# One Silu activation each for x and z in a selective-scan layer, with two activation tables loaded in turn

## The edit

- x: the three activations, the clamp and the product are replaced by one Silu of 128x1024 in place (`act_x_silu`), in tile 3.
- z: the copies z0 and z1 out of PSUM become Silu activations; three activations over z, the clamp on DVE and POOL's product in each tile go.
- Silu is in another table set than Exp and Ln. So ACT loads the set of Silu in tile 3 and the set of Exp and Ln behind h at the end of tile 3: two loads for each of 15 groups, and two in the prologue.
- Between the two loads ACT may take no Exp or Ln. For that the decay rows of tile 3 are made ahead of the scores on PE and their exponential ahead of the first load on ACT; z moves from tile 2 to tile 3 and c2, c3 from tile 3 to tile 2; the small `act_ln2` steps move to tile 0 of the next group.
- DVE scans "a" at the end of tile 2 instead of the start of tile 3, and both norms' statistics go from tile 0 to tile 3 of the group before.
- In the prologue the scale of the first norm of group 1, and its statistics on DVE, come ahead of z and x.

```diff
-            for step, when in zip(steps, ((g, 1), (g, 2), (g + 1, 0), (g + 1, 0), (g + 1, 1), (g, 3), (g + 1, 1),
+            for step, when in zip(steps, ((g, 1), (g, 2), (g, 3), (g + 1, 0), (g + 1, 1), (g, 3), (g + 1, 1),
...
-    LATE = [["x0", "x1"], ["b0", "b1"], ["z0", "z1", "a"], ["c2", "c3"]]
+    LATE = [["x0", "x1"], ["b0", "b1"], ["c2", "c3", "a"], ["z0", "z1"]]
...
-            SE.activation(zt[par][:, n, :], fr.bank(key)[:], ACT.Copy).then_inc(z_ready.sem, 1)
+            SE.activation(zt[par][:, n, :], fr.bank(key)[:], ACT.Silu).then_inc(z_ready.sem, 1)
...
-    def act_x_sigmoid(act, f, par, step):
-        xsig = xraw[:, par, :, 0:GT]
-
-        if step == 0:
-            act.wait_ge(conv_step.sem, conv_step.of(f))
-            SE.activation(xsig, xt[par][:], ACT.Exp, scale=-1.0).then_inc(xsig_step.sem, 1)
...
+    def act_x_silu(act, f, par):
+        act.wait_ge(conv_step.sem, conv_step.of(f))
+        SE.activation(xt[par][:], xt[par][:], ACT.Silu).then_inc(xt_ready.sem, 1)
...
-            if step == NB * KC:
-                dve.wait_ge(conv_step.sem, conv_step.of(f, NB * KC))
-                DVE.tensor_scalar(xt[par][:], xt[par][:], SILU_MIN, None, ALU.max).then_inc(conv_step.sem, 1)
-                continue
...
-        if key == "zheld":
-
-            dve.wait_ge(zsig_step.sem, zsig_step.of(f, 1))
-            DVE.tensor_scalar(zsig[par][:], zsig[par][:], EXP_MAX, None, ALU.min).then_inc(zheld.sem, 1)
-        if key == "xt":
-            dve.wait_ge(xsig_step.sem, xsig_step.of(f))
-            DVE.tensor_tensor(xt[par][:], xraw[:, par, :, 0:GT], xt[par][:], ALU.mult).then_inc(xt_ready.sem, 1)
...
-            pl.wait_ge(zsig_step.sem, zsig_step.of(g))
-        apart(pl, t)
-        PL.tensor_tensor(zt[par][:, :, col(i)], zsig[par][:, :, col(i)], zt[par][:, :, col(i)], ALU.mult
-                         ).then_inc(zt_ready.sem, 1)
-        pl.wait_ge(zt_ready.sem, zt_ready.of(t))
+            pl.wait_ge(z_ready.sem, z_ready.of(g))
...
-        if f is not None and i:
+        if f is not None and i in (1, 2):
             for key in SOON[i]:
                 pe_front(pe, f, fu, fr, key)
+        if i == TG - 1:
+            if f is not None:
+                pe_front(pe, f, fu, fr, "c0")
+            pe_decay_rows(pe, t, i, par)
+            if f is not None:
+                pe_front(pe, f, fu, fr, "c1")
         pe_scores(pe, t, i, g, par)
         pe_turns(pe, t, i, g, par, fr)
+        if i < TG - 1:
+            pe_decay_rows(pe, t, i, par)
         if f is not None:
...
-        if f is not None and i == 3:
-            act_x_sigmoid(act, f, fu, 2)
+        if i == TG - 1:
+            act_decay_rows(act, t)
+            if f is not None:
+                act.preload_act_table_set("silu_and_others")
+                act_x_silu(act, f, fu)
         if f is not None and i:
             for key in SOON[i]:
                 act_front(act, f, fu, fr, key)
         if not begin:
             act_square(act, t - 1, 1 - tp)
+        if i == 0 and due(g - 2):
+            act_ln2(act, g - 2, 0)
         act_turned(act, t, i, tp, fr)
-        if i == 0:
-            act_z_sigmoid(act, g, par, 2)
+        if i < TG - 1:
+            act_decay_rows(act, t)
+        if i == 0 and due(g - 2):
+            act_ln2(act, g - 2, 1)
         if f is not None and i == 1:
             act_softplus(act, f, 0)
-        if f is not None and i == 3:
-            act_z_sigmoid(act, f, fu, 0)
         if f is not None:
             for key in LATE[i]:
                 act_front(act, f, fu, fr, key)
-        if f is not None and i == 2:
-            act_x_sigmoid(act, f, fu, 0)
...
-        if i == 3 and due(g - 1):
-            act_ln2(act, g - 1, 0)
-        if f is not None and i == 2:
-            act_x_sigmoid(act, f, fu, 1)
         if i == 3 and norm:
             act_h(act, g + 2, par, dyn)
-        if f is not None and i == 3:
-            act_z_sigmoid(act, f, fu, 1)
-        if i == 3 and due(g - 1):
-            act_ln2(act, g - 1, 1)
+        if i == 3:
+            if f is not None:
+                act.preload_act_table_set("natural_log_exp_and_others")
+            else:
+                for step in range(2):
+                    act_ln2(act, g - 1, step)
...
-            dve_conv(dve, f, fu, range(5, 9))
+            dve_conv(dve, f, fu, range(5, NB * KC))
         if f is not None and i == 3:
-            dve_front(dve, f, fu, fr, "a")
             dve_front(dve, f, fu, fr, "c1")
         dve_scores(dve, t, tp)
-        if i == 0 and norm:
-            dve_stats(dve, g + 2, dyn)
+        if i == 0 and g == 0:
+            dve_stats(dve, 2, static)
...
-            dve_front(dve, f, fu, fr, "zheld")
-            dve_front(dve, f, fu, fr, "xt")
+            if g + 3 < GROUPS:
+                dve_stats(dve, g + 3, dyn)
...
+        if f is not None and i == 2:
+            dve_front(dve, f, fu, fr, "a")
...
         act_softplus(act, 0, 1)
-        for key in ("b1", "b2", "b3", "z0", "z1"):
+        for key in ("b1", "b2", "b3"):
             act_front(act, 0, 0, fr, key)
-        act_z_sigmoid(act, 0, 0, 0)
-        act_x_sigmoid(act, 0, 0, 0)
-        act_front(act, 0, 0, fr, "c0")
-        act_x_sigmoid(act, 0, 0, 1)
-        act_front(act, 0, 0, fr, "c2")
-        act_x_sigmoid(act, 0, 0, 2)
-        act_front(act, 0, 0, fr, "c3")
         act.wait_ge(loaded_second, 16)
         act_ln1_scale(act, 1)
+        act.preload_act_table_set("silu_and_others")
+        for key in ("z0", "z1", "c2", "c3", "c0"):
+            act_front(act, 0, 0, fr, key)
+        act_x_silu(act, 0, 0)
         act_h(act, 1, 1, static)
-        act_z_sigmoid(act, 0, 0, 1)
+        act.preload_act_table_set("natural_log_exp_and_others")
```

More of the change, by code:

```diff
@@ L32 @@
 RMS_EPS = float(np.finfo(np.float32).eps)
-SILU_MIN = -44.0
-EXP_MAX = float(np.exp(np.float32(-SILU_MIN)))
 NE, FH = 8, 256
@@ L267, in attention @@
     xraw = sb("xraw", [P, 2, NB, KC - 1 + GT])
-    zsig = [sb("zsig0", [P, NB, GT]), m_flat[:, NH * P:].rearrange("p (n l) -> p n l", n=NB)]
     wraw, wf = m_flat[:, 0:PROJ], mg_flat[:, 0:WCOLS]
@@ L310, in attention @@
     hist_ready = sig("conv_history_ready")
-    conv_step = sig("conv_steps", NB * KC + 1)
-    xsig_step = sig("x_sigmoid_steps", 3)
+    conv_step = sig("conv_steps", NB * KC)
     xt_ready = sig("xt_ready")
@@ L376, in attention @@
     SOON = [["h"], ["dt0", "dt1"], ["b2", "b3"], ["c0", "c1"]]
-    LATE = [["x0", "x1"], ["b0", "b1"], ["z0", "z1", "a"], ["c2", "c3"]]
+    LATE = [["x0", "x1"], ["b0", "b1"], ["c2", "c3", "a"], ["z0", "z1"]]
     FRONT = [SOON[i] + LATE[i] for i in range(TG)]
-    FIRST = ["h", "x0", "x1", "dt0", "dt1", "b0", "b1", "a", "b2", "b3", "z0", "z1", "c0", "c1", "c2", "c3"]
+    FIRST = ["h", "x0", "x1", "dt0", "dt1", "b0", "b1", "a", "b2", "b3", "z0", "z1", "c2", "c3", "c0", "c1"]
     def fr_uses(f, g):
@@ L386, in fr_uses @@
                    "b3": (bt_ready, 4), "z0": (z_ready, 1), "z1": (z_ready, 2), "a": (scan_ready, 1),
-                   "c0": (cta_ready, 1), "c1": (ctd_ready, 1), "c2": (cta_ready, 2), "c3": (cta_ready, 3)}
+                   "c2": (cta_ready, 1), "c3": (cta_ready, 2), "c0": (cta_ready, 3), "c1": (ctd_ready, 1)}
         def made(key):
@@ L759, in act_front @@
                 act.wait_ge(cleared.sem, CLEARED + 1)
-            if key == "c0" and due(f - 2):
+            if key == "c2" and due(f - 2):
                 act.wait_ge(yy_done.sem, yy_done.of((f - 2) * TG + TG - 1))
@@ L776, in act_softplus @@
             SE.activation(dta[:], dta[:], ACT.Ln, bias=1.0).then_inc(dta_ready.sem, 1)
-    def act_x_sigmoid(act, f, par, step):
-        xsig = xraw[:, par, :, 0:GT]
-        if step == 0:
-            act.wait_ge(conv_step.sem, conv_step.of(f))
-            SE.activation(xsig, xt[par][:], ACT.Exp, scale=-1.0).then_inc(xsig_step.sem, 1)
-        if step == 1:
-            act.wait_ge(xsig_step.sem, xsig_step.of(f, 1))
-            SE.activation(xsig, xsig, ACT.Ln, bias=1.0).then_inc(xsig_step.sem, 1)
-        if step == 2:
-            act.wait_ge(xsig_step.sem, xsig_step.of(f, 2))
-            SE.activation(xsig, xsig, ACT.Exp, scale=-1.0).then_inc(xsig_step.sem, 1)
-    def act_z_sigmoid(act, f, par, step):
-        if step == 0:
-            act.wait_ge(z_ready.sem, z_ready.of(f))
-            if due(f - 2):
-                act.wait_ge(zt_ready.sem, zt_ready.of((f - 2) * TG + TG - 1))
-            SE.activation(zsig[par][:], zt[par][:], ACT.Exp, scale=-1.0).then_inc(zsig_step.sem, 1)
-        if step == 1:
-            act.wait_ge(zheld.sem, zheld.of(f))
-            SE.activation(zsig[par][:], zsig[par][:], ACT.Ln, bias=1.0).then_inc(zsig_step.sem, 1)
-        if step == 2:
-            act.wait_ge(zsig_step.sem, zsig_step.of(f, 2))
-            SE.activation(zsig[par][:], zsig[par][:], ACT.Exp, scale=-1.0).then_inc(zsig_step.sem, 1)
+    def act_x_silu(act, f, par):
+        act.wait_ge(conv_step.sem, conv_step.of(f))
```

(8 more changed lines are left out.)

7 lines of the change are left out of this document (removed).

## What the kernel has to compute

```python
proj = rmsnorm(layernorm(x)) @ w_in_proj             # 128 -> z 256, x 256, B 512, C 512, dt 8
x = silu(conv(x) + conv_b)                           # causal convolution, 4 taps
dt = softplus(dt_raw @ w_dt + b_dt)
y = ssd_scan(x, mean(dt), B, C, A_log) + x * D       # decays M = exp(lcs_l - lcs_i), state from chunk to chunk
y = rmsnorm(y * silu(z), w_norm_out)
x = x0 + layernorm(residual + y @ w_out_proj)
x = x + layernorm(experts(layernorm(x)))             # top 2 of 8
```

## Baseline

| | us |
|---|---|
| median of 3 runs | 900.22 |
| lowest and highest run | 895.56, 902.69 |
| the profiled execution | 898.79 |
| its span, from the first to the last instruction | 896.1 |

### Profiler output for the unedited kernel

One profiled execution on the slowest core, in us unless ns is written; L12 is line 12 of the kernel. 1 busy time (PEld: TensorE's weight loads), 2 busy tenths in 40 slices (PEclk: granted clock), 3 DMA queues, 4 the chain that ended last, 5 costly groups with the idle time before them and its releaser, 6 DMA issues.

```text
span 896.1 us, 24952 instructions
## 1 busy us (share of the span) xinstructions
PE 787.5 (88%) x7882; PEld 679.0 (76%) x7882; DVE 736.2 (82%) x2282; ACT 659.9 (74%) x1623; POOL 524.1 (58%) x974
## 2 busy tenths in 40 slices
PE   4599999889989899998989999987979799999990
PEld 2488788777777777777777777776768699999990
DVE  5687888998989889898989988888867778888880
ACT  4688888787877778787777877775458577877871
POOL 6153354364656556465655646563565887777785
PEclk9899999999999999999999999999779999999995
DMA  6200000010102112030112000000245476666640
GB/s 191 45 2 6 5 4 17 2 36 10 45 11 59 29 53 79 13 93 14 25 36 74 13 9 11 11 12 9 58 124 146 117 204 182 180 182 186 184 110 0
DMA packets 61324, 57.96 MB, mean 65 GB/s; under 512 B 17863, under 2 KB 45021, under 8 KB 61195
## 3 DMA queue, kind: packets, MB, share of 16 engines
q1 hardware_dynamic: 56235, 47.80, 20.7%
q0 software_dynamic: 4960, 8.58, 2.8%
HBM read 44.14 MB, written 19.99 MB: 72 GB/s over the span
## 4 chain that ended last, share of the span: by engine, by line
PE 27%; DVE 26%; issue 20%; POOL 13%; ACT 8%; DMA 2%; SPq 1%; POOLq 1%; DVEq 0%; ACTq 0%
POOL out_dram L2296 6%; DVE xt L828 5%; PE bank L916 5%; POOL moe_y L2291 4%; DVE mg L1083 4%; PE bank L714 3%; PE bank L988 2%; PE bank L716 2%; PE bank L715 2%; PE bank L903 2%; DVE ob L1139 2%; DVE y L1098 2%; DVE state L1113 2%; ACT h L681 2%; PE bank L934 2%
## 5 line engine op out<-in xcount | busy, mean ns | idle before, releaser
L1074 POOL TENSOR_TENSOR y<-y,zt 128x256 f32<-128x256 f32 x64 | 46.8, 731 | 176.5 <-DVE y L1101 91.3
L1000 ACT ACTIVATE m<-bank 128x512 f32<-128x512 f32 x128 | 69.3, 596 | 67.9 <-PE bank L903 67.9
L714 PE MATMUL bank<-thi,whi 128*128 128x512 f32 x224 | 97.9, 437 | 19.5 <-DVE cs L852 15.9
L2203 PE MATMUL bank<-moe_w,moe_hid 128*128 x728 | 107.0, 277 | 0.0
L2296 POOL DMA_INDIRECT out_dram<-moe_y,moe_token x91 | 91.3, 1003 | 19.6 <-issue 10.7
L2166 PE MATMUL bank<-moe_h_turned,moe_w_now 128*128 128x128 f32 x728 | 99.3, 281 | 0.5 <-DMA moe_w_now<-pair_weights 0.5
L2203 PEld LDWEIGHTS bank<-moe_w,moe_hid 128*128 128x128 f32 x728 | 96.4, 193 | 0.0
L1083 DVE TENSOR_TENSOR mg<-bank,m 128x512 f32<-128x512 f32 x128 | 82.2, 684 | 13.8 <-PE bank L916 13.3
L2166 PEld LDWEIGHTS bank<-moe_h_turned,moe_w_now 128*128 128x128 f32 x728 | 90.8, 196 | 1.4 <-issue 1.4
L715 PE MATMUL bank<-tlo,whi 128*128 128x512 f32 x224 | 90.4, 404 | 0.0
L716 PE MATMUL bank<-thi,wlo 128*128 128x512 f32 x224 | 90.4, 404 | 0.0
(11 more groups left out here) (259 smaller groups left out, 2302.3 us busy)
## 6 DMA issues: line engine op xcount, KB each, us to landing
moe_w_now<-pair_weights SPq DMA_DIRECT2D x91, 259.0 KB, 2.8
moe_block_in<-pair_rows SPq DMA_DIRECT2D x91, 66.5 KB, 2.4
pair_weights<-in_L_ffn_W_dram SPq DMA_DIRECT2D x31, 128.0 KB
parts<-csplit SPq DMA_DIRECT2D x128, 8.0 KB
rows<-csplit SPq DMA_DIRECT2D x128, 4.0 KB
pair_rows<-spare_row SPq DMA_DIRECT2D x29, 66.5 KB, 3.1
out_dram<-moe_y,moe_token POOLq DMA_INDIRECT x91, 2.7
pair_rows<-xall,row_index POOLq DMA_INDIRECT x64, 2.6
```

The lines of the kernel that those rows point to most:

```text
L714: PE.matmul(bank[:], whi[:, w], thi[:], start=True, stop=False)
L2203: mm = PE.matmul(o, hid[:, u % HID, k, n, :], w2[:, bass.ds(e, 1), n, :].rearrange("p o d -> p (o d)"), start=False, stop=n == FB - 1, ski ...
```

## Timing with the edit

The kernel now needs 1.7% less time.

| | before | changed |
|---|---|---|
| median of 4 runs, us | 901.46 | 883.74 |
| lowest and highest run | 895.56, 902.82 | 882.37, 886.76 |
| profiled execution, its span | 898.79, 896.1 | 882.37, 880.4 |

The ratio is 0.9833, with a 95% interval of 0.9804 to 0.9862: 1.7% faster.

What follows compares the result with a forecast made beforehand. PE was taken as nearest to the bound, its four waits deciding the gain. Terms -2.2 + 0.9 + 4 - 2.7 - 2.2 = -2.2 on 898.79 gave 896.6, and 898.0 for the median; range 884 to 924.

Steps and rivals of the forecast that it cites:

- The four waits that I named: PE's waits in a steady group: 0.53 before "a", 0.97 before c1, 0.41 before h's transposes, 1.42 before tile 0's state products.
- the sum (-2.2): Whole kernel: steady groups -2.2, early groups +0.9, clock +4, prologue -2.7, last group -2.2; together -2.2 us.
- "a", -0.4: Tile 2, PE's wait of 0.53 for ACT's logits copy: the first exponential of x goes, -0.4 us a group.
- Tile 3, 0.0: Steady group's tile 3: a new PE wait of 1.3 replaces 0.97 before c1; net 0.0 us, ends -0.1 and +0.3.
- Loads, 0.1 each beyond 1.28: Each table load on the chain costs 0.1 us beyond its 1.28; two in a steady group, one in an early group.
- Early groups, +0.9: Three early groups: later transposes of x against waits that go, and 0.1 for a load; +0.3 each, +0.9 us.
- The clock, +4: PE's new wait in tile 3 lowers the granted clock in 4 more of 15 groups, at 1.0 each: +4 us.
- Rival 1: PE's new wait in tile 3 takes the clock down every time: +11 to +16 us, near 912; chance 0.12.
- The bound of 1.5: PE's new wait in tile 3: from about 1.5 us on, it was to decide for the clock falling every time.
- Both ends: Prologue: PE's h of group 1 earlier, -2.7 us (other end 0); last group: wait for DVE's state gone, -2.2 (0 to -4).
- Rival 3: Loads cost only 1.28, clock holds in tile 3, early groups even, last group gives 4: near 889 us; chance 0.27.

Runs made afterwards that it cites:

- the run with the small product on POOL: Kernel before, with POOL's product of z by its sigmoid cut from 128 columns to 1 in each tile: 884.87 us, ratio 0.9848.

## Afterwards

### Why the prediction missed

**The step that failed: what bounds a group.** I took PE's waits one by one and followed each only to its releaser, and counted the work that DVE and POOL save as nothing outside them. The four waits that I named add up to 3.33 of the 3.66 us; I did not ask for the other 0.33, in which the wait of 0.18 in tile 2 lies, and there the change got back 0.32. And the earlier trace rows already had DVE at 35.18 beside PE's 35.42, and the page's chain that ended last, which I did not weigh, had DVE in 26% of it; after the change it has 5% (the chain of before, then of after):

```profile
PE 27%; DVE 26%; issue 20%; POOL 13%; ACT 8%; DMA 2%; SPq 1%; POOLq 1%; DVEq 0%; ACTq 0%
```

```profile
PE 57%; issue 14%; POOL 13%; ACT 6%; DVE 5%; DMA 2%; POOLq 1%; SPq 0%; DVEq 0%; ACTq 0%
```

In the timeline of before DVE has no gap from the first of these rows to the end of its scan, 1.05 ahead of the second and 20 us later:

```profile
350.84 1.41 DVE L845 TENSOR_SCALAR dtv<-bank,bdt 128x512 f32<-128x512 f32 x2 [0.64 <-ACT dta L736]
371.98 0.69 DVE L869 COPY ct<-bank 128x512 f32<-128x512 f32 x1 [1.05 <-PE bank L716]
```

The failed sentence is that POOL's four products show no share on PE's waits except by tile 0's. They had one through DVE: the run with the small product on POOL, alone, gives the kernel before 0.6 a group. In the change the step's 0.31 shows as the wait in tile 2 that went, 0.32 a group or 3.5 in eleven, and no term of my sum held it. The Trainium skill, "SBUF — State Buffer", section "Who interferes with whom", has the rule that I should have weighed: a DVE instruction with two operands in SBUF and a POOL instruction that reads SBUF share an interface, and the later one waits. The step's end 0.05 behind the product's agrees with it. The clamp has one such operand; that the product held it up too rests on the one run in which both fell, and why it did stays open.

Of the 13.5 by which the sum (-2.2) missed the traces (-15.7), 6.2 lie in the ten steady groups, 4.1 in the start and the experts, 1.7 in the group that grows into the steady ones, which my sum gave no term, 1.1 in the early groups and 1.2 at the end; the prologue went 0.7 the other way.

**"a", -0.4.** Measured -0.37, but for half the reason given: in the kernel before the same edit is worth nothing. It counts here because c1 no longer awaits DVE's scan.

**Tile 3, 0.0.** Measured +0.08 with the wait of 1.43 where I had 1.3 to 1.6, at the place and for the reason given.

**Loads, 0.1 each beyond 1.28.** Measured 0.01 to 0.02, so the term of 2.2 was too dear; a further load adds 1.28 to the wait. The load of 1283 ns agrees with both pages of the Trainium skill that I named; the drain of some 1.38 behind it in "ScalarE: Activation LUTs", section "What ACT_TABLE_LOAD costs", shows in no row here.

**Early groups, +0.9.** Measured -0.16: two things met by luck. Tile 3 did get longer, 1.49 over the three (decays to h 9.17, 9.69 and 9.36, now 9.90 or 9.91). But ahead of it they are 1.65 shorter, 1.00 of that in the first: behind the prologue's wait of 5.48 its clock was at 0.50, behind the 2.56 of now it is not (table of windows, before, then changed), and my sum had no term for that.

```profile
39.00:43.00 4.00, 3.71 (x22) 3.04 (x22) 0.69 (x1) 1.58 (x3) 0.18 (x1) 0.50 0.05 11
35.00:39.00 4.00, 4.00 (x36) 3.34 (x37) 1.54 (x3) 3.83 (x8) 0.75 (x2) 1.00 0.06 15
```

**The clock, +4.** Too large, and at the wrong place. Four steady groups have a drop, at 1.3 each, against three before at 1.0 to 1.4: one more, not four. All stand behind tile 0's wait, which grew from 1.42 to 1.69, and none in tile 3. Rival 1's wait of 1.43 takes no clock in any of 15 groups; with 2.72 it does in every steady group. The loop that loses its clock in each pass, in the section on HAM oscillation of the Trainium skill's "TensorE: Matmul & The Clock Gate", is what the trace with one more load shows in its steady groups; in the change it is not. The bound of 1.5 did not hold even in the trace that I took it from. The slow group of the earlier trace rows lost its clock behind a wait of 1.45, and behind one of 1.64 in the next group it stayed (timeline of PE, then the windows behind):

```profile
464.80 1.08 PE L988 MATMUL bank<-xw,btok 128*128 128x64 f32 x8 [1.45 <-issue]
504.96 1.08 PE L988 MATMUL bank<-xw,btok 128*128 128x64 f32 x8 [1.64 <-POOL xw L1052]
```

```profile
467.00:469.00 2.00, 2.00 (x7) 1.10 (x5) 0.82 (x2) 1.07 (x4) 1.05 (x2) 0.50 0.46 137
505.00:509.00 4.00, 4.00 (x33) 3.25 (x33) 3.29 (x6) 2.64 (x6) 3.32 (x5) 1.00 0.01 3
```

**Both ends.** Prologue -1.96 for -2.7; the end -3.59 for -2.4, each within the bounds given. The start's -2.43 and the experts' -1.7 belong to the execution.

Rival 3, at 889, had the loads, the clock in tile 3, the early groups and the last group nearest; it too lacks DVE and POOL. Of the change's parts, POOL's product is the one that runs show to gain: left out of the kernel before but for a small rest, it gives 15; put back into the changed kernel, it costs 4. What the clamps and the product that DVE lost are worth by themselves no run shows. The statistics' move gave nothing. The scan's move, which gains 12 alone in the kernel before, costs 7 inside the change. The loads cost 19, and c0 behind them 12. How the parts add up exactly stays open, as each one's worth depends on the others.

### What to carry to other kernels

An engine that is busy without a gap for half a loop can set that half, even if each wait on the main engine looks small: follow a wait back until an engine was idle, not only to its releaser, and add the waits up until nothing is left over. It need not set it: in the changed kernel DVE has no gap from 344.53 to 363.8 either, and PE waits for it nowhere there. Work taken off an engine can pay on its neighbour, so look for instructions that take 0.50 here and 0.19 there. When an instruction is put into a queue, such as a table load, the first thing to do is to move what others await (the copy of c0, xw) ahead of it.
